# A six-stage decoder on one core: split float32r passes for the projections of cross attention, ScalarE copies for all values, and combine weights of the experts fetched by DMA

### Which function is being tuned?

```python
# the experts: 8 of width 176, two chosen for a token, and a shared one of width 352
scores = softmax(x @ gate_w.T)
topk_w, topk_i = top_k(scores, 2)
topk_w = topk_w / (topk_w.sum(-1) + 1e-20) * 2.5
combine = zeros((T, E)).at[arange(T)[:, None], topk_i].set(topk_w)
g = silu(einsum('td,edf->etf', x, w_gate)) * einsum('td,edf->etf', x, w_up)
y = einsum('te,etd->td', combine, einsum('etf,efd->etd', g, w_down))
return y + (silu(x @ sw_gate) * (x @ sw_up)) @ sw_down

# cross attention: 16 heads of 64, INNER = 1024; x is ctx_1024, the latents are the tokens
xn, ln = layernorm(x), layernorm(latents)
q = ln @ Wq
k, v = split(concatenate([xn @ Wkv, ln @ Wkv], axis=1))
qn, kn = rmsnorm(q) * scale, rmsnorm(k)
attn = softmax(where(mask, qn @ kn.T, -max))
return (attn @ v) @ Wout + bout
```

### What does the change do?

Experts: routing transposes the combine weights in float32 and stores them, a row for each expert, to a DRAM tensor. SyncE then loads, for each expert chunk and group of 512 tokens, the row of its expert into all of its partitions (256 KB in one or two transfers, into a ring of four). VectorE multiplies with that tile in SBUF, where it multiplied with the result of the bfloat16 matmul in PSUM; that matmul and the split of the weights into three bfloat16 parts are gone. The down product runs four chunks behind, and ScalarE's copy of the finished sum comes after its cast.

Cross attention: weights (once) and normalized tokens (once a sequence, on GpSimd) are split into two float32r parts, and each projection is three passes over the parts where it was one float32 matmul. ScalarE copies all four value chunks; VectorE copied two of them. The ring of q and k chunks has 8 places where it had 12. The mask lies in 32 partitions, a row for each sequence, and a column of the identity picks one; it lay in one partition.

```diff
         comb = sb("comb", [S, NB, NE])
-        rest = sb("rest", [S, NB, NE])
-        parts = sb("parts", [S, NB, 3 * NE], BF16)
-        bank = [K.bank[i][:].bitcast(BF16) for i in range(8)]
-        dv, shift_s, ex, parts_s, cT_p = sem("dve"), sem("shifted"), sem("exp"), sem("parts"), sem("cT_ps")
+        rows = sb("rows", [NE, NB * S])
+        dv, shift_s, ex, comb_s, cT_p = sem("dve"), sem("shifted"), sem("exp"), sem("comb"), sem("cT_ps")
+        rows_s = [sem(f"rows{n}") for n in range(2)]
...
-            engine_copy(K.combT[0:3 * NE, 512 * i:512 * i + 512], bank[i][0:3 * NE, 0:512])
+            engine_copy(rows[:, 512 * i:512 * i + 512], K.bank[i][0:NE]).then_inc(rows_s[i % 2], 1)
+        @block.sync
+        def _(sp):
+            for i in range(NG):
+                sp.wait_ge(rows_s[i % 2], i // 2 + 1)
+                sp.dma_start(K.comb_rows[:, 512 * i:512 * i + 512], rows[:, 512 * i:512 * i + 512]
+                             ).then_inc(K.comb_out, 16)
+            sp.wait_ge(K.comb_out, 16 * NG)
...
             then(nc.vector.reciprocal(inverse[:], total[:]))
-            then(nc.vector.scalar_tensor_tensor(out=comb[:], in0=comb[:], scalar=2.5, in1=over(inverse[:]),
-                                                op0=ALU.mult, op1=ALU.mult))
-            then(nc.vector.tensor_copy(parts[:, :, 0:NE], comb[:]))
-            then(nc.vector.tensor_tensor(rest[:], comb[:], parts[:, :, 0:NE], ALU.subtract))
-            then(nc.vector.tensor_copy(parts[:, :, NE:2 * NE], rest[:]))
-            then(nc.vector.tensor_tensor(rest[:], rest[:], parts[:, :, NE:2 * NE], ALU.subtract))
-            nc.vector.tensor_copy(parts[:, :, 2 * NE:], rest[:]).then_inc(parts_s, 1)
+            nc.vector.scalar_tensor_tensor(out=comb[:], in0=comb[:], scalar=2.5, in1=over(inverse[:]),
+                                           op0=ALU.mult, op1=ALU.mult).then_inc(comb_s, 1)
...
         rstd = sb("rstd", [S, 4])
-        g_ps, u_ps, c_ps, yT_ps, y_ps = K.bank[0:2], K.bank[2:4], K.bank[4:6], K.bank[6], K.bank[7]
-        g_p, u_p, c_p = sem("gate_ps"), sem("up_ps"), sem("comb_ps")
+        WIDE = 4
+        wide = sb("wide", [128, WIDE, 512])
+        g_ps, u_ps, yT_ps, y_ps = K.bank[0:2], K.bank[2:4], K.bank[6], K.bank[7]
+        g_p, u_p, wide_s = sem("gate_ps"), sem("up_ps"), [sem(f"wide{n}") for n in range(WIDE)]
...
         block = ctx.enter_context(nc.Block())
+        def pieces(j):
+            c = 128 * j
+            cuts = sorted({c, c + 128} | {FE * k for k in range(NE) if c < FE * k < c + 128})
+            return [(lo // FE, lo - c, hi - c) for lo, hi in zip(cuts, cuts[1:])]
+        arrivals = [0] * (NG * NEC)
+        for n in range(NG * NEC):
+            arrivals[n] = (arrivals[n - WIDE] if n >= WIDE else 0) + 16 * len(pieces(n % NEC))
+        @block.sync
+        def _(sp):
+            for n in range(NG * NEC):
+                wait(sp, h_s, n - (WIDE - 1))
+                for k, lo, hi in pieces(n % NEC):
+                    sp.dma_start(wide[lo:hi, n % WIDE, :],
+                                 K.comb_rows[k, 512 * (n // NEC):512 * (n // NEC) + 512].partition_broadcast(hi - lo)
+                                 ).then_inc(wide_s[n % WIDE], 16)
...
                                                 hidp[0][:, n % PARTS].bitcast(F32), ALU.subtract).then_inc(hl_s, 1)
-                    if j == 3:
+                    if j == 5:
...
                             wait(dve, u_s, n + 1)
-                            wait(dve, c_p, t * NEC + (j + 1))
-                            nc.vector.tensor_tensor(hid[:, n % RING], up[:, b], c_ps[b][:], ALU.mult).then_inc(h_s, 1)
+                            m = t * NEC + j
+                            wait(dve, wide_s[m % WIDE], arrivals[m])
+                            nc.vector.tensor_tensor(hid[:, n % RING], up[:, b], wide[:, m % WIDE], ALU.mult
+                                                    ).then_inc(h_s, 1)
...
                             nc.vector.tensor_tensor(hid[:, n % RING], u_ps[b][:], gate[:, b], ALU.mult).then_inc(u_s, 1)
-                    if j == 4 and live(t - 1, NG):
+                    if j == 5 and live(t - 1, NG):
...
                         nc.scalar.activation(gate[:, j % 2], g_ps[j % 2][:], ACT.Silu).then_inc(g_s, 1)
+                    n = t * NJ + j - 1
+                    if live(n, NG * NJ) and t < NG + (j == 0):
+                        first(n)
...
                         nc.scalar.copy(yT[:], yT_ps[:]).then_inc(yT_s, 1)
-                    n = t * NJ + j - 1
-                    if live(n, NG * NJ) and t < NG + (j == 0):
-                        first(n)
...
                         product(u_ps[b], K.wup, c, xT).then_inc(u_p, 1)
-                        if j < NEC:
-                            wait(pe, h_s, t * NEC + max(j - 1, 0))
-                            nc.tensor.matmul(c_ps[b][:], K.expert_ofb[:, c:c + 128], K.combT[:, bass.ds(t * 512, 512)],
-                                             start=True, stop=True).then_inc(c_p, 1)
...
-    QK = [(1, K.wq1, 0), (1, K.wq1, 512), (1, K.wkv1, 0), (1, K.wkv1, 512), (0, K.wkv1, 0), (0, K.wkv1, 512)]
-    V = [(1, INNER), (1, INNER + 512), (0, INNER), (0, INNER + 512)]
+    KV = INNER
+    QK = [(1, 0), (1, 512), (1, KV), (1, KV + 512), (0, KV), (0, KV + 512)]
+    V = [(1, KV + INNER), (1, KV + INNER + 512), (0, KV + INNER), (0, KV + INNER + 512)]
...
                             wait(pool, raw_s, i * NC + (c + 1))
-                            nc.gpsimd.tensor_tensor(qk[:, b, c].rearrange("s (h d) -> s h d", h=8),
-                                                    qk[:, b, c].rearrange("s (h d) -> s h d", h=8),
+                            nc.gpsimd.tensor_tensor(qk[:, (i * NC + c) % RING].rearrange("s (h d) -> s h d", h=8),
+                                                    qk[:, (i * NC + c) % RING].rearrange("s (h d) -> s h d", h=8),
...
                                                     ).then_inc(qkg_s, 1)
+                    if c == 1 and live(t - 1, NB):
+                        i, b = t - 1, (t - 1) % 2
+                        wait(pool, nT_s, i + 1)
+                        wait(pool, v_p, (i - 3) * 4)
+                        nc.gpsimd.tensor_copy(nTp[0][:, i % 4], nT[:, b]).then_inc(nTh_s, 1)
+                        wait(pool, nTh_s, i + 1)
+                        nc.gpsimd.tensor_tensor(nTp[1][:, i % 4], nT[:, b], nTp[0][:, i % 4].bitcast(F32), ALU.subtract
+                                                ).then_inc(nTp_s, 1)
...
                     nc.gpsimd.tensor_tensor(xb[:, b], K.X[:, i, :], K.bout[:], ALU.add).then_inc(xb_s, 1)
-                i, b = t - 2, p
-                if live(i, NB):
-                    wait(pool, v_p, (i - 1) * 4)
-                    nc.gpsimd.tensor_copy(nT2[:, b], nT[:, b]).then_inc(nT2_s, 1)
...
                                                 AX, ALU.add).then_inc(ss_s, 1)
-                    if live(i4, NB):
-                        for n in V_AT.get(s, ())[:1]:
-                            wait(dve, v_p, i4 * 4 + (n + 1))
-                            wait(dve, pv_p, (i4 - 1) * 8)
-                            src, c0 = V[n][0], V[n][1] - INNER
-                            nc.vector.tensor_copy(v[:, b4, src, c0:c0 + 512], proj[n % 2][:]).then_inc(v_c[0], 1)
...
                         wait(dve, raw_s, i * NC + (c + 1))
-                        nc.vector.tensor_tensor(qk[:, b, c].rearrange("s (h d) -> s h d", h=8),
-                                                qk[:, b, c].rearrange("s (h d) -> s h d", h=8),
+                        nc.vector.tensor_tensor(qk[:, (i * NC + c) % RING].rearrange("s (h d) -> s h d", h=8),
+                                                qk[:, (i * NC + c) % RING].rearrange("s (h d) -> s h d", h=8),
...
             act.wait_ge(K.wx1_in, K.n_in[K.wx1_in.name])
+            for n in range(3):
+                c = slice(INNER * n, INNER * n + INNER)
+                nc.scalar.copy(w_p[0][:, c], K.w_raw[:, c]).then_inc(wh_s, 1)
+            act.wait_ge(w_s, 3)
...
                 wait(act, ss_s, i * NC + (c - 1))
-                nc.scalar.activation(sq[:, c % 2], qk[:, b, c], ACT.Square).then_inc(sq_s, 1)
+                nc.scalar.activation(sq[:, c % 2], qk[:, (i * NC + c) % RING], ACT.Square).then_inc(sq_s, 1)
...
                     if live(i4, NB):
-                        for n in V_AT.get(s, ())[1:]:
+                        for n in V_AT.get(s, ()):
...
                             wait(act, pv_p, (i4 - 1) * 8)
-                            src, c0 = V[n][0], V[n][1] - INNER
-                            nc.scalar.copy(v[:, b4, src, c0:c0 + 512], proj[n % 2][:]).then_inc(v_c[1], 1)
+                            src, c0 = V[n][0], V[n][1] - KV - INNER
+                            nc.scalar.copy(v[:, b4, src, c0:c0 + 512], proj[n % 2][:]).then_inc(v_c[n % 2], 1)
...
             pe.wait_ge(prep, 2)
-            pe.wait_ge(prep2, 1)
+            pe.wait_ge(w_s, 3)
```

(97 more changed lines are left out.)

### What did one profiled run look like?

The page is one execution under the profiler, slowest core; times in us unless marked ns, Lnnn a source line. Parts: engine busy times, 40 slices in busy tenths (PEclk is TensorE's granted clock), DMA queues, the critical chain, the costliest instruction groups (busy, mean ns, idle before and its releaser), DMA issues. The chain is left out here.

```text
span 1802.0 us, 35746 instructions
## 1 busy us (share of the span) xinstructions
PE 1599.3 (89%) x11762; PEld 1106.1 (61%) x11788; DVE 1364.8 (76%) x3356; ACT 1167.1 (65%) x2997; POOL 1032.5 (57%) x1380
## 2 busy tenths in 40 slices
PE   5999997599999778659999999999999999998565
PEld 3666665377777557625666666666666666666332
DVE  3777774667676658759988988988988988886685
ACT  3777774354545367447777777777777777764485
POOL 2444544156556547576666666666666666650287
PEclk9999999799999979979999999999999999999655
DMA  7200000000000000000000000000000000000000
GB/s 202 67 2 2 2 2 2 1 1 1 1 1 1 1 1 1 1 0 1 1 2 1 1 1 1 1 1 1 1 1 1 1 1 2 1 2 1 4 23 23
DMA packets 25896, 16.42 MB, mean 9 GB/s; under 512 B 4617, under 2 KB 25073, under 8 KB 25586
## 3 DMA queue, kind: packets, MB, share of 16 engines
q1 hardware_dynamic: 25714, 14.14, 2.9%
HBM read 12.04 MB, written 2.10 MB: 8 GB/s over the span
## 5 line engine op out<-in xcount | busy, mean ns | idle before, releaser
L1437 ACT ACTIVATE e_prob<-psum,e_neg_max 128x256 f32<-128x256 f32 x512 | 235.5, 471 | 193.5 <-DVE e_neg_max L1322 131.4
L1270 POOL TENSOR_TENSOR e_rs<-e_ssm,minus_half 128x8 f32<-128x8 f32 x192 | 339.9, 1770 | 16.0
L1322 DVE TENSOR_REDUCE e_neg_max<-psum 128x2 f32<-128x512 f32 x256 | 163.0, 679 | 74.9 <-PE psum L1515 74.9
L796 POOL TENSOR_TENSOR c_hid_part<-wg,c_hid_part 128x512 fp32r<-128x512 f32 x112 | 144.8, 1296 | 118.3 <-ACT c_hid_part L853 117.8
L1268 POOL TENSOR_SCALAR e_ssm<-e_ss 128x8 f32<-128x8 f32 x192 | 58.1, 303 | 253.3 <-DVE e_ss L1342 253.2
L1556 PEld LDWEIGHTS psum<-ident,e_qk 128*128 128x128 f32 x768 | 93.3, 141 | 128.2 <-issue 120.9
L1532 PE MATMUL psum<-ident,e_prob 128*128 128x128 f32 x1024 | 161.9, 281 | 7.9 <-DVE e_probT L1328 7.7
L371 ACT ACTIVATE a_prob<-psum,a_neg_max 128x128 f32<-128x128 f32 x512 | 139.2, 389 | 19.3 <-DVE a_neg_max L307 19.3
L1336 DVE TENSOR_SCALAR e_prob<-e_prob,e_rden 128x256 f32<-128x256 f32 x512 | 147.0, 351 | 4.5
L1515 PE MATMUL psum<-e_kT,e_qT 64*128 64x256 f32 x1024 | 145.9, 404 | 0.0
L1532 PEld LDWEIGHTS psum<-ident,e_prob 128*128 128x128 f32 x1024 | 112.7, 141 | 53.3 <-issue 53.0
(11 more groups left out here) (277 smaller groups left out, 3916.9 us busy)
## 6 DMA issues: line engine op xcount, KB each, us to landing
ctx_tok<-in_ctx SPq DMA_DIRECT2D x4, 512.0 KB, 8.0
out_dram<-f_xo SPq DMA_DIRECT2D x32, 64.0 KB, 1.5
x_tok<-in_x SPq DMA_DIRECT2D x4, 448.0 KB, 6.6
wkv<-in_L_xattn_Wkv SPq DMA_DIRECT2D x1, 1024.0 KB, 7.5
expert_of<-in_c_expert_of SPq DMA_DIRECT2D x1, 704.0 KB, 6.6
wg<-in_L_ffn_w_gate SPq DMA_DIRECT2D x1, 704.0 KB, 4.5
wu<-in_L_ffn_w_up SPq DMA_DIRECT2D x1, 704.0 KB, 5.7
wd<-in_L_ffn_w_down SPq DMA_DIRECT2D x1, 704.0 KB, 6.7
```

The source lines that it names most:

```text
L796: nc.gpsimd.tensor_tensor(hidp[1][:, n % PARTS], hid[:, n % RING], hidp[0][:, n % PARTS].bitcast(F32), ALU.subtract).then_inc(hl_s, 1)
L1270: nc.gpsimd.tensor_tensor(rs[:, c], ssm[:, c], K.half[:, 0:8], ALU.pow).then_inc(rs_s, 1)
L1322: nc.vector.tensor_reduce(neg_max[:, b4, h0:h0 + 3:2], score[odd][:].rearrange("q (h k) -> q h k", h=2), AX, ALU.max, negate=True).then_in ...
L1437: last = nc.scalar.activation(prob[:, b4, h], score[odd][:, 256 * n:256 * n + 256], ACT.Exp, bias=neg_max[:, b4, h:h + 1], accum_out=den[: ...
```

### What were the times without the change?

| | before |
|---|---|
| median of 3 runs | 1800.4 us (1797.7 to 1800.56) |
| profiled execution, its own time | 1804.15 us |
| span in the trace | 1802.0 us |
| busy over the span | PE 89%, PEld 61%, DVE 76%, ACT 65%, POOL 57% |
| experts, about | 362 to 620 us of the span |
| cross attention, about | 775 to 1640 us |
| transfers from issue to landing (median) | 256.0 KB 2.7 and 2.8 us; x_tok, 448.0 KB, 6.6 us |

### What was expected?

The prediction took TensorE to bound both changed stages; 58 us from cross attention and 24 us from the experts made 82 us, less some 12 us given back, for 1730 us, with a range of 1706 to 1756 us.

### Faster or slower?

Run time went down by 2.4%.

The kernel after takes 1757.66 us (median of 4 runs, 1755.3 to 1759.82) beside 1800.48 us for the kernel before (1797.7 to 1801.65). The ratio is 0.9764, with a 95% interval of 0.9747 to 0.9781. That is 43 us less where 70 were forecast, 1.7 us outside the range.

What follows compares the result with a forecast made beforehand.

Steps and rivals of the forecast that it cites:

- 58 us: Cross attention: the predicted saving from taking 0.18 us off each of ten projections in each of 32 sequences.
- 0.18 us for each projection: Cross attention: a projection falls from 0.86 us in float32 to 0.68 us as three float32r passes.
- the value copies: Cross attention: ScalarE's two more copies, awaited by both value banks, turn some gain into waits; part of some 12 us given back.
- 24 us forecast: Experts: dropping the combine matmul from 88 chunks saves 0.27 us each (2.31 to 2.04 us), 24 us.
- The fetches by DMA: Experts: rival that 88 loads of 3.8 us can't keep up, ending about 1818 us; slower given 0.05; 2.7-2.8 us loads argue against.
- The set-up costs: Outside the two stages' savings: splitting weights and storing and fetching combine rows add a few us, within some 12 given back.

### Why was the prediction wrong?

The direction was right, and the size was not: 1730 us with 1706 to 1756 was forecast, and the change took the kernel from 1800.5 to 1757.7 us.

**Main cause.** The forecast took cross attention to be bound by TensorE alone, because TensorE was busy for 97% of it, and so counted every shortened projection in full: 58 us. The stage shrank by 29.3 us, from 910.0 to 880.7. VectorE stood right behind TensorE: in its fixed order it worked through each sequence with one long idle stretch, of about 2 us, in which it waited for the scores that TensorE reached only behind a block of output products. Starting each sequence late by that stretch, it came late with its results: once projections were shorter, TensorE waited for VectorE's copy of the transposed q, and for value copies of ScalarE, which had waited for VectorE's maxima. Three runs show it. With one value copy of each pair put back on VectorE, the shorter projections took only 10.3 us off the stage instead of 29.3. With VectorE made 0.83 us slower in each of 32 sequences by an exchange of two of its instructions, the kernel became 25 us slower. And with nothing changed but TensorE's output products, moved out of VectorE's idle stretch, the kernel after fell from 1757.7 to 1739.1 us, with TensorE busy in all of 480 us in the middle of the stage. A sequence then took 25.42 us where it had taken 27.10 before the change and 26.08 after: all that the projections save came through.

**The step that was mis-sized: 0.18 us for each projection.** A projection of three float32r passes was priced at 0.68 us, from a stretch of the experts in which such products follow one another. Between transposes of 128 columns, and with them, six single projections of a sequence save 0.15 us each and two pairs 0.33 a pair: 1.56 us instead of 1.8, or 50 us instead of 58. The other 21 us were lost mostly to waits: TensorE's wait for VectorE's copy of the transposed q grew from 0.30 to 0.60 us in a sequence, and a new one of 0.29 us came for the value copies, 19 us in 32 sequences.

**The step that pointed the wrong way: the value copies.** The forecast feared that two more copies on ScalarE would turn the gain into waits, and gave back part of 12 us for it. A wait for the value copies did come, 0.29 us in a sequence or 9 us in all, but leaving two of them on VectorE was worse: moved alone, in the kernel before, they took 5 us off the stage, and with them left on VectorE the passes lost 19 of the 29 us. ScalarE had the room and VectorE had not. Busy time said so only weakly (744 us for VectorE and 629 for ScalarE of 865 before the change).

**The experts: 24 us forecast, 17 measured.** The combine matmul went at the price forecast (a chunk in which TensorE did not wait took 2.04 us, from 366.04 to 368.08, where it had taken 2.31), but the operand that came in its stead lay in SBUF and no longer in PSUM. VectorE's multiplication then had both inputs in SBUF and ran into GpSimd's subtraction: 1.02 us in the mean instead of 0.69, and 1.50 instead of 1.30 us for GpSimd. TensorE, which had not waited for VectorE in this stage before, waited 7.8 us for it, about the 7 us missing. With the other operand, the product of up and gate, put into PSUM and the fetches left as they were, both returned to 0.69 and 1.30 us, TensorE's waits fell to 3.1 us and the stage shrank by 4.5 of the 7 us. The waits that were left come right behind the operations with which VectorE ends the layer norm of a token group; what would remove them isn't shown. The Trainium skill says in "SBUF — State Buffer", section "Who interferes with whom", that a VectorE instruction with two SBUF inputs contends with a GpSimd instruction that reads SBUF, that the port pair they share is an exclusive lock, and that the order of issue decides which of them blocks. The trace agrees: a multiplication begun at 489.55 us, 0.30 us behind GpSimd's start, ended at 491.10, 0.55 us behind GpSimd's end, where 0.69 us is its whole time when it runs alone.

**What held.** The fetches by DMA kept up, as argued: VectorE waited 2.3 us for them in the whole stage. The set-up costs that were allotted a few us (weights split, combine weights stored) came to nothing in the sum: the stretches that hold them became 2.0 and 0.4 us shorter. That the old set-up of the bfloat16 parts and of the mask, which went, pays for them is likely and not shown.

### What carries over to other kernels?

An engine that is busy for 97 to 99% of a stage bounds it only until it is made faster; ahead of counting a saving in full, look for the engine that comes next and read its timeline through one period. Here VectorE ran with one long gap, its order of work was the next bound, and the gap, there before the change with 2.29 us, showed what to move. Read lost time from start to start as well: before the change TensorE showed 0.13 us of idle time in a sequence, and yet began the work behind one projection 0.30 us later than the projection needed. Price a product by a place with the same neighbours, not by a stream of its own kind. When an operand moves from PSUM to SBUF, or an instruction moves in VectorE's order, check which GpSimd operation it will run beside.

### What did the runs show of the hardware?

- Four scalings of 128x256 on VectorE take 1.14 us, and 1.93 to 1.97 us beside a GpSimd multiplication of 1.04 us, though they themselves are unchanged and only stand elsewhere in time (behind an exchange of two other VectorE instructions, and behind a move of TensorE's output products). They lose about 0.8 us, GpSimd's operation nothing.
- Eight output products (16 matmul records) cost 1.78 us in one block and 2.17 us in three pieces (0.86, 0.66 and 0.64 us for six, six and four records). The two pieces between scores and value products cost 0.2 us more than 0.11 us for each record; the piece between transposes costs no more.
- Three float32r passes of 512 columns cost 0.68 us behind one another and 0.79 us between short transposes; one plain float32 product of that width costs 0.86 us in either place.
